# Loading the first feed-forward layer's weights into SBUF that the delta rule has freed, the norm's scale applied in the VectorE copy, and new lists of both stages

**Profile.** One profiled execution on the slowest core, in us unless ns is written; L12 is line 12 of the kernel. 1 busy time (PEld: TensorE's weight loads), 2 busy tenths in 40 slices (PEclk: granted clock), 3 DMA queues, 4 the chain that ended last, 5 costly groups with the idle time before them and its releaser, 6 DMA issues.

```text
span 2422.3 us, 51811 instructions
## 1 busy us (share of the span) xinstructions
PE 2201.4 (91%) x15089; PEld 1757.9 (73%) x15089; DVE 1700.8 (70%) x5026; ACT 1219.0 (50%) x3278; POOL 1215.9 (50%) x1802
## 2 busy tenths in 40 slices
PE   4799999999988569999999999999999999999997
PEld 4688888888877537777777777777777777676765
DVE  3588888888985046767676766667676767777774
ACT  3455555565542025555555555555555555555553
POOL 0545645645544145454454545455555656565653
PEclk9799999999999579999999999999999999999999
DMA  3000000000000500000000000000000000000000
GB/s 96 1 6 6 10 5 5 10 5 5 10 6 10 182 5 1 0 0 0 0 0 0 0 0 0 0 1 6 13 10 13 9 13 9 13 9 13 9 13 9
DMA packets 28454, 30.40 MB, mean 13 GB/s; under 512 B 5353, under 2 KB 27207, under 8 KB 28359
## 3 DMA queue, kind: packets, MB, share of 16 engines
q1 hardware_dynamic: 26632, 28.88, 3.6%
q10 hardware_dynamic: 1728, 0.26, 0.1%
HBM read 20.75 MB, written 8.39 MB: 12 GB/s over the span
## 4 chain that ended last, share of the span: by engine, by line
PE 57%; issue 3%; POOL 2%; DVE 1%; POOLq 0%; DVEq 0%; ACT 0%
PE f_H L1322 13%; PE f_H L1334 7%; PE f_F L1228 7%; PE f_F L1229 7%; PE f_O L1280 5%; PE f_T L1264 5%; PE f_S L1253 4%; PE f_H L1289 3%; PE f_F L1238 2%; PE f_H L1325 1%; POOL f_rstd L1727 1%; PE f_H L1302 1%; DVE f_x L1439 1%; PE f_H L1296 1%; PE f_H L1309 1%
## 5 line engine op out<-in xcount | busy, mean ns | idle before, releaser
L1322 PE MATMUL f_H<-f_zT,r_w 128*128 128x128 f32 x2560 | 331.6, 283 | 2.4 <-ACT f_gel L1607 1.2
L1322 PEld LDWEIGHTS f_H<-f_zT,r_w 128*128 128x128 f32 x2560 | 302.2, 193 | 24.9 <-issue 10.6
L1412 DVE CUSTOM_DVE_ANT_0 f_masked<-r_mask,f_S 128x256 f32<-128x256 f32 x512 | 189.1, 415 | 125.2 <-PE f_S L1253 122.4
L1667 POOL TENSOR_TENSOR f_rot<-f_rc,f_rs 128x512 f32<-128x512 f32 x128 | 162.9, 1273 | 224.7 <-DVE f_rs L1399 221.5
L1579 ACT ACTIVATE f_E<-f_masked,f_nmax 128x256 f32<-128x256 f32 x512 | 255.1, 502 | 40.8 <-DVE f_nmax L1412 39.4
L1432 DVE COPY f_ET<-f_T 128x512 f32<-128x512 f32 x256 | 174.5, 682 | 74.8 <-PE f_T L1264 74.6
L1661 POOL TENSOR_TENSOR f_rn<-f_rf,r_nhalf 128x8 f32<-128x8 f32 x128 | 213.7, 1670 | 10.7
L1228 PE MATMUL f_F<-r_wqkv,f_xT 128*128 128x512 f32 x384 | 199.9, 603 | 1.3 <-DVE f_rs L1399 0.8
L1229 PE MATMUL f_F<-r_wqkv,f_xT 128*128 128x512 f32 x384 | 197.9, 597 | 0.0
L1425 DVE TENSOR_SCALAR f_E<-f_E,f_rsum 128x256 f32<-128x256 f32 x512 | 189.8, 412 | 9.1
L1334 PE MATMUL f_H<-r_w,r_uT 128*128 128x256 f32 x768 | 176.5, 380 | 0.7 <-ACT f_gel L1611 0.5
(11 more groups left out here) (231 smaller groups left out, 5297.9 us busy)
## 6 DMA issues: line engine op xcount, KB each, us to landing
x_norm<-r_X SPq DMA_DIRECT2D x32, 128.0 KB, 1.7
f_xn<-x_norm SPq DMA_DIRECT2D x32, 128.0 KB, 2.1
out_dram<-f_y SPq DMA_DIRECT2D x32, 128.0 KB, 1.7
r_X<-in_x_dram SPq DMA_DIRECT2D x2, 1792.0 KB, 11.1
r_wqkv<-in_wqkv_dram SPq DMA_DIRECT2D x1, 3072.0 KB
r_w<-in_w_dram SPq DMA_DIRECT2D x2, 1364.0 KB, 11.9
r_rope<-in_rope_dram SPq DMA_DIRECT2D x1, 2048.0 KB
r_w<-in_w_dram SPq DMA_DIRECT2D x2, 640.0 KB
```

The lines of the kernel that those rows point to most:

```text
L1322: mm = pe.matmul(bank[:, i * W:(i + 1) * W], w1[:, l, k, cols], zT[:, k, :], start=(k == 0), stop=(k == 1))
L1412: low = dve.tensor_tensor_reduce(masked[g % 2][:, j, :], mask[:, window, :], S[g % 2][:, j * 256:(j + 1) * 256], 1.0, 3e38, ALU.add, ALU.m ...
```

**Old kernel.**

| what | value |
|---|---|
| time, median of 3 runs | 2426.29 us (2419.15 to 2427.78) |
| the profiled execution's own time | 2424.13 us |
| its span in the trace | 2422.3 us |
| busy over the span | PE 91%, DVE 70%, ACT 50%, POOL 50% |
| delta rule, 40 to 740 us: busy | PE 620.53, DVE 588.70, ACT 382.34, POOL 359.59 us; PE clock 0.95 |
| end of the delta rule, 740 to 800 us: busy | PE 40.75, DVE 25.33, POOL 15.89 us; PE clock 0.80 |
| setup, 820 to 840 us | DMA share 0.96, 316 GB/s; DVE 0.94, ACT 0.00 us; PE clock 0.50 |
| start of the feed-forward part, 860 to 900 us | PE busy 28.25 of 40 us; PE clock 0.67, then 0.86 |
| feed-forward part, 1020 to 1700 us: busy | PE 661.84, DVE 470.68, ACT 366.86, POOL 344.61 us; PE clock 1.00 |

**Task.**

```python
x = layernorm(x + delta_attention(x))      # q, k, v by projection, short convolution, silu; chunks of 32; moving average mixed in; rms norm; Wo
x0 = x
for l in range(2):
    h = shift_token(x)                     # second half of the channels comes from the token before
    q, k, v = split(h @ wqkv[l]);  q, k = rotary(l2norm(q) * q_scale[l]), rotary(l2norm(k) * k_scale[l])
    x = x + local_attention(q, k, v) @ wo[l]          # 8 heads of 64, windows of 128, one window back
    h = shift_token(x)
    h = (h - mean(h)) / sqrt(var(h) + 1e-5) * ln_g[l] + ln_b[l]
    a, g = split(h @ w1[l] + b1[l])        # 256 -> 2 x 682
    x = x + (a * gelu(g)) @ w2[l] + b2[l]
return layernorm(x0 + x)
```

**Patch.**

`setup` and the block that clears semaphores are gone. The delta rule's tiles that only its first stages use are taken from the right side of SBUF and given back; the tiles of the feed-forward part's first layer are laid over them. SyncE waits until the last window has left those stages, then issues the loads of layer 0 among the last stores; GpSimd fills the mask and the constants, and clears the old semaphores, ahead of its step for the last window. The second layer's weights have tiles of their own and load at the start of the feed-forward part. `w1` is no longer multiplied by the norm's scale: the copy of the turned norm from PSUM moves from ScalarE (one instruction) to VectorE (two, each with scale and shift), and `b1` is loaded as it is. On VectorE and GpSimd the delta rule gets one more wait at the first doubling. All the lists of both stages are laid out anew.

```diff
-        ORDER_PE = "EDDEEDEEPDDPDPEDPPDPDDDDPDDFEDDEDFDDEDEDFDDFDFDFD"
-        ORDER_DVE = "EFEFFFDFDFDEDFEDDEDDFDDEEFDDFDDDFFDDEFDDEDDFEDDFD"
-        ORDER_ACT = "DEDEDPDFPDFPDEEPDDPFDEFDFEDFDFDFFDF"
-        ORDER_POOL = "DPDDDEDFDDDFDPDEDDFFF"
+        ORDER_PE = "DEDEEDDDPPDPDEPPDDEPDDEPDDFDDEDDFDEEDDEDFDDFDFDDF"
+        ORDER_DVE = "EFEDFDDFFFFDDFDDEFDEDEDFDEDFDEDDFFDEDFDDDEDDFEDDF"
+        ORDER_ACT = "DDDEDPPDFPDEFPEDPEDFDEFDFFEDDFFDDFF"
+        ORDER_POOL = "PPDDDFDDDEDDFDDFDEFFD"
...
+        front.close()
+        ffn_weights(nc, outer, t)
+        def front_over(eng):
+            for b in range(B):
+                eng.wait_ge(*fam_full(NW - 1, 1 + b))
+                eng.wait_ge(*em_ready(NW - 1, b))
+            eng.wait_ge(*est_ready(NW - 1))
...
             for w in range(NW - 3, NW + 1):
+                if w == NW - 1 and fill:
+                    fill()
                 step(w, w % 2)
...
+                        if i == 0:
+                            dve.wait_ge(*C_ready(w - 1, b, NLEV - 1))
...
+                            pool.wait_ge(*C_ready(w - 1, b, NLEV - 1))
...
+            def fill():
+                front_over(pool)
+                pool.memset(t["mask"][:], 0.0).then_inc(filled, 1)
+                pool.memset(t["uT"][:, FULL, :], 1.0).then_inc(filled, 1)
+                for l in range(DEPTH):
+                    pool.memset(t["w1tail"][l][:], 0.0).then_inc(filled, 1)
...
+                for old in old_signals:
+                    pool.sem_clear(old)
...
-            with sp.Fori(0, NW) as w:
+            load_small(sp, a, t)
+            with sp.Fori(0, NW - 2) as w:
                 for b in range(B):
                     store(w, b)
-            sp.wait_ge(stored, 16 * UNITS)
+            front_over(sp)
+            load_front(sp, a, t)
+            for w in (NW - 2, NW - 1):
+                for b in range(B):
+                    store(w, b)
...
 # ffn_layers, TensorE's list
             do(att, scores, 0)
             do(mlp, out_project)
             do(frt, xT_turn)
+            do(att, scores, 1)
             do(mlp, shift_down)
-            do(att, scores, 1)
+            do(att, probs_turn, 0)
             do(mlp, shift_back)
             do(frt, project, 0)
-            do(att, probs_turn, 0)
             do(frt, project, 1)
             do(mlp, z_turn)
             do(att, probs_turn, 1)
+            do(mlp, hidden, 0, 0)
             do(mlp, hidden, 0, 1)
-            do(mlp, hidden, 0, 0)
-            do(att, probs_turn, 2)
             do(frt, project, 2)
-            do(att, attend, 0)
             do(mlp, hidden, 1, 0)
             do(mlp, hidden, 1, 1)
-            do(att, probs_turn, 3)
+            do(att, probs_turn, 2)
             do(frt, qk_turn, 0)
             do(mlp, down, 0)
             do(mlp, down, 1)
             do(frt, qk_turn, 1)
+            do(att, probs_turn, 3)
+            do(att, attend, 0)
             do(att, attend, 1)
...
+        def zT_out(l, w, b):                       # VectorE
+            n = n_of(l, w, b)
+            dve.wait_ge(*h1_full(n, 1))
+            for k in range(2):
+                out = dve.tensor_scalar(zT[:, k, :], H1[:, k * W:(k + 1) * W], ln[:, 0, l, k:k + 1], ln[:, 1, l, k:k + 1],
+                                        ALU.mult, ALU.add)
+            out.then_inc(zT_ready.sem, 1)
...
-        def zT_out(l, w, b):                       # ScalarE
-            n = n_of(l, w, b)
-            act.wait_ge(*h1_full(n, 1))
-            act.activation(zT[:].rearrange("p c k -> p (c k)"), H1[:, 0:2 * W], ACT.Copy)\
-                .then_inc(zT_ready.sem, 1)
...
 # VectorE's list, its first half
             do(att, row_max, 0)
             do(att, row_max, 1)
             do(mlp, residual)
+            do(att, shares, 0)
             do(mlp, stats)
-            do(att, shares, 0)
+            do(att, row_max, 2)
             do(mlp, stats_shifted)
-            do(att, row_max, 2)
+            do(att, probs_out, 0)
             do(att, shares, 1)
             do(mlp, normed)
-            do(att, probs_out, 0)
             do(frt, norm_sum, 0)
+            do(mlp, zT_out)
             do(frt, by_cos, 0)
...
 # ffn_layers, SyncE
+        for out, src in layer_loads([w[1] for w in (wqkv, wo, w1, w2)], a, 1):
+            sp.dma_start(out, src).then_inc(loaded1, 16)
+        sp.wait_ge(t["stored"], 16 * UNITS)
...
-        with ExitStack() as delta:
-            held = delta_layer(nc, delta, t, a, x_norm_dram)
-
-            with nc.Block() as block:
-                @block.gpsimd
-                def _(pool):
-                    for sem in held:
-                        pool.sem_clear(sem)
+        delta_layer(nc, ctx, t, a, x_norm_dram).close()
         with ExitStack() as ffn:
-            t.update(ffn_resident(nc, ffn))
-            setup(nc, ctx, a, t)
-            ffn_layers(nc, ffn, t, x_norm_dram, out)
+            ffn_layers(nc, ffn, t, a, x_norm_dram, out)
```

More of the change, by code:

```diff
@@ L80, in along, with delta_layer @@
     return ap.unsqueeze(2).broadcast_to([ap.shape[0], ap.shape[1], n])
-def setup(nc, sems, a, t):
+def delta_layer(nc, outer, t, a, x_norm_dram):
     with ExitStack() as ctx:
[L88 to L147, removed]
-        @block.gpsimd
-        def _(pool):
[L151 to L210, removed]
@@ L213, in delta_layer, with fb @@
-def delta_layer(nc, sems, t, a, x_norm_dram):
-    with ExitStack() as ctx:
+        front, spent = ExitStack(), ExitStack()
         def sb(name, shape, dt=F32):
             return ctx.enter_context(nc.sbuf_tensor("a_" + name, shape, dt))
+        def fb(name, shape, dt=F32):
+            return front.enter_context(nc.sbuf_tensor("a_" + name, shape, dt, side="right"))
         def pb(name):
             return ctx.enter_context(nc.psum_tensor("a_" + name, [P, 512], F32))
-        held = []
         def sem(name):
-            held.append(sems.enter_context(nc.semaphore("a_" + name)))
-            return held[-1]
+            return outer.enter_context(nc.semaphore("a_" + name))
@@ L239, in signals, with fsem, fsignal, fsignals @@
             return EachSignal([sem(f"{name}{b}") for b in range(B)], per)
+        old_signals = []
+        def fsem(name):
+            old_signals.append(spent.enter_context(nc.semaphore("a_" + name)))
+            return old_signals[-1]
+        def fsignal(name, per=1):
+            return Signal(fsem(name), per)
+        def fsignals(name, per=1):
+            return EachSignal([fsem(f"{name}{b}") for b in range(B)], per)
         def by_pair(name, shape):
             return [[sb(f"{name}{g}{b}", shape) for b in range(B)] for g in range(2)]
-        def each(name, shape):
-            return [sb(f"{name}{b}", shape) for b in range(B)]
+        def each(name, shape, of=sb):
+            return [of(f"{name}{b}", shape) for b in range(B)]
@@ L248, in delta_layer @@
         X, ident, nhalf = t["X"], t["ident"], t["nhalf"]
-        wA = sb("wA", [P, 2, 3 * D])
-        wbeta = sb("wbeta", [P, 2, AH])
-        wmix = sb("wmix", [P, 2, AH])
-        wgate = sb("wgate", [P, 2, P])
-        wdec = sb("wdec", [P, 2, AH])
-        wdecw = sb("wdecw", [P, 2, D])
+        wA = fb("wA", [P, 2, 3 * D])
+        wbeta = fb("wbeta", [P, 2, AH])
+        wmix = fb("wmix", [P, 2, AH])
+        wgate = fb("wgate", [P, 2, P])
+        wdec = fb("wdec", [P, 2, AH])
+        wdecw = fb("wdecw", [P, 2, D])
@@ L257, in delta_layer @@
         woA = sb("woA", [P, 2, D])
         rmsw = sb("rmsw", [P, 1])
-        cw = sb("cw", [P, NF, CK])
-        cmix = sb("cmix", [AH, CK])
-        mbias = sb("mbias", [AH, 1])
-        mhalf = sb("mhalf", [AH, 1])
+        cw = fb("cw", [P, NF, CK])
+        cmix = fb("cmix", [AH, CK])
+        mbias = fb("mbias", [AH, 1])
+        mhalf = fb("mhalf", [AH, 1])
         tables = sb("tables", [P, NLEV + 2, P])
-        xT = sb("xT", [P, B, 2, P])
-        pre = [sb(f"pre{g}", [P, NF, B, CK - 1 + P]) for g in range(2)]
@@ L267, in delta_layer @@
-        prem = [sb(f"prem{g}", [AH, B, CK - 1 + P]) for g in range(2)]
-        conv = [sb(f"conv{g}", [P, NF, B, P]) for g in range(2)]
-        convm = [sb(f"convm{g}", [AH, B, P]) for g in range(2)]
-        th = sb("th", [P, NF, B, P])
-        thm = sb("thm", [AH, B, P])
-        s1 = sb("s1", [P, NF, B, P])
-        s1m = sb("s1m", [AH, B, P])
-        gate = [sb(f"gate{g}", [P, B, P]) for g in range(2)]
-        s2 = sb("s2", [P, 4, B, P])
-        gth = [sb(f"gth{g}", [P, 2, B, P]) for g in range(2)]
@@ L277, in delta_layer @@
-        gam = sb("gam", [P, 2, B, P])
-        inn = sb("inn", [P, 2, B, P])
-        ema = sb("ema", [P, 2, B, P])
-        est = sb("est", [P, 2, B])
-        xw = each("xw", [P, D])
-        beta = each("beta", [P, 2, AH])
+        xT = fb("xT", [P, B, 2, P])
+        pre = [fb(f"pre{g}", [P, NF, B, CK - 1 + P]) for g in range(2)]
+        prem = [fb(f"prem{g}", [AH, B, CK - 1 + P]) for g in range(2)]
+        conv = [fb(f"conv{g}", [P, NF, B, P]) for g in range(2)]
```

(167 more changed lines are left out.)

53 lines of the change are left out of this document (22 added, 31 removed).

**Outcome.** The kernel now needs 1.2% less time.

| what | before | after |
|---|---|---|
| time, median | 2425.47 us (2419.15 to 2427.78, 4 runs) | 2395.45 us (2393.68 to 2398.12, 4 runs) |
| ratio to before, 95% interval | | 0.9881 [0.986, 0.9902] |
| span of the profiled execution | 2422.3 us | 2393.4 us |
| its granted clock, mean | 0.961 | 0.979 |

The kernel became 1.2% faster: 30 us, not the 65 us that were forecast. The spans of the two traces differ by 28.9 us, and they can be cut at the same events in both: the last instruction of the delta rule on VectorE, the first matmul of the feed-forward part, and the first matmul of the output projection of units 1, 33 and 64 (32 units pass through each of the two layers, 64 in all).

A forecast was written before the change was run, and what follows sets the result against it. The prediction saw nothing useful running at the handover and TensorE bounding the feed-forward part. From 2426 us it took 56 for the handover, added 3 for GpSimd's fills, took 12 for the feed-forward part: 2361 us, range 2332 to 2393.

The forecast's parts named there:

- The handover: Between delta rule and feed-forward part: of 63.3 us about 7 us stay, loads hidden; removes 56 us.
- GpSimd's fills ahead of the last step: End of the delta rule: GpSimd's fills and clears there may give 3 us back.
- The steps of the feed-forward part: TensorE, 97% busy, bounds: up to 38 us gained at the token shift, 26 us given back; net 12 us gained.
- its only regular wait: TensorE at the token shift, 0.6 us a unit: eight score matmuls cover it, up to 38 us over 64 units.
- strongest way to a slower time: Lists misfit: copy on VectorE holds TensorE 1.3 us a unit (83 us), delta rule's steps lengthen (24 us): 2442 us.
- The norm's copy: Feed-forward part: one ScalarE instruction becomes two on VectorE; 0.4 us a unit back, 26 us.
- The delta rule: First stage, TensorE idle 79 of 700 us: new lists could win or lose a share; 0, with 20 us either way.

**Why the prediction was wrong.**

**The main cause of the measured outcome.** The kernel became 30 us faster because the gap between the stages shrank from 63.3 to 5.5 us (-58 us) and the delta rule ended 28 us earlier; layer 0 of the feed-forward part gave 11 us more, and layer 1 took 67 back. With every list and the ScalarE copy put back and only the handover kept, the gap was 4.7 us, so that saving is the handover's. And with two lines of the lists put back (VectorE's `finish` behind its last copy of turned probabilities, and GpSimd's rows ahead of its rotary table) the changed kernel took 2347.3 instead of 2395.4 us: these two places cost 48 us. The handover alone wasn't worth its 58 us in the total, though: that kernel took 2412.9 us, 9 less than the 2421.8 us of the kernel before, run beside it, because the norm's copy in two instructions and the down projection's last chunk over 43 rows came with it, and its units were longer by 51 us over both layers.

**The handover: right.** The forecast kept 7 us of the 63.3, allowed 3 us for GpSimd's fills ahead of the last step, and said that the loads would be hidden. The trace shows 5.5 us, with the loads issued at 709 to 731 us and the stage ending at 764.6.

**The steps of the feed-forward part: the step that failed.** The forecast had this part 12 us shorter; it became 57 us longer. It took "its only regular wait", for the token shift, from a stretch of 1020 to 1700 us, nearly all of it layer 0, and spread it "over 64 units". In layer 1 before the change that wait stood in one of 28 units. TensorE waited there 0.8 us a unit, at an earlier place of its list, for the next rows from GpSimd: only layer 1 has the last norm, three more instructions on VectorE and three on GpSimd, and these stand ahead of the rows. So the gain from covering the token shift could be had only in layer 0, while two moves of the new lists lengthened layer 1's own chain. The rotary table ahead of the rows put 0.72 us into it (with that move alone undone the wait fell from 1.6 to 0.9 us and layer 1 by 28.6 us); `finish` ahead of the last copy held `attend` by up to 0.6 us (alone undone: 24.5 us); together 50.0 us, with the units at a lower clock that went with these waits. The forecast's strongest way to a slower time put the misfit into the norm's copy and not here.

The last 17 of the 67 us are not taken apart by a run: with both moves undone a unit of layer 1 is still 0.5 us above before, with the copy's second instruction and the 43 rows in it.

**The norm's copy: right in mechanism, the price somewhat smaller.** Forecast 0.4 us a unit; TensorE waits 0.39 us in each of 64 units. From the first turn of the norm's result to the first hidden matmul, a unit took 0.89 us before and 1.21 after, 0.32 more. With one plain copy in place of the two instructions, scale and shift left out, it took 0.90, and layer 0 fell by 0.30 us a unit. So VectorE instead of ScalarE cost nothing; the second instruction did. With the scale applied in ScalarE's copy (and the old lists) the same stretch took 1.28 us: two instructions of 455 ns in place of one of 383 ns.

**Left out altogether: the shorter last chunk.** Two matmuls a unit over 43 instead of 128 rows look like less work. With 128 rows back, layer 0 fell by 0.32 us a unit (23.40 to 23.08), 10 us in all. In layer 1 another chain ends last: an ordinary unit fell by 0.13 us, more units ran at a lower clock, and the layer's sum stayed. The total changed by 8 us.

**Layer 0 as a whole.** Forecast -12 us for all 64 units, measured -11.0 us for the 32 of layer 0. The wait of 0.6 us went; the copy cost 0.32 and the 43 rows 0.29. These three sum to about nothing, so some 0.4 us a unit came from elsewhere in the new lists. Most of it lies behind the first hidden matmul, in spite of the 43 rows: from there to the unit's end it took 14.67 us before, 15.05 with the old lists in the otherwise changed kernel, and 14.61 after. Which move gave it no run shows.

**The delta rule: mis-sized.** Forecast 0, with 20 us either way; measured -28.3 us. With the old lists put back in the otherwise changed kernel the stage ended at 787.6 us; in the changed kernel and in five others with its lists it ended between 764.0 and 768.0 us. So 20 to 24 us are the lists'. From the start to the end of the stage, before, with the old lists put back, and after (columns: stretch, length, then busy us of PE, PEld, DVE, ACT, POOL, each with its count, and the granted clock, DMA share and GB/s):

```profile
0.00:792.87 792.87, 678.43 (x5088) 622.04 (x5088) 621.29 (x1530) 404.36 (x1169) 378.24 (x666) 0.94 0.04 13
```

```profile
0.00:787.61 787.61, 673.81 (x5088) 617.36 (x5088) 621.94 (x1530) 404.23 (x1169) 381.24 (x673) 0.95 0.07 22
```

```profile
0.00:764.62 764.62, 646.59 (x5088) 594.82 (x5088) 618.85 (x1530) 402.68 (x1169) 388.06 (x673) 0.97 0.07 23
```

TensorE did the same 5088 matmuls in each. Its idle time didn't shrink: 114, 114 and 118 us. What fell is its busy time, by 27 us from the second kernel to the third, and the clock tells most of that: it stood at the lower of its two levels for 92, 80 and 41 us of the stage. In layer 1 a pair of projection matmuls took 1.92 us at the lower level and 1.02 at the upper; by that the 40 us fewer at the lower level are worth nearly 20 us, an estimate; the 5 us between the two kernels with the old lists are of this kind too. So the new lists gained by a clock that fell less often and not by shorter waits, which was no term of the forecast. What in the lists kept the clock up isn't shown.

**How the sum came near.** The forecast was 65 us of gain and the result is 30. The feed-forward part came out 69 us worse than forecast, the delta rule 28 and the handover 5 us better; without the delta rule's unforeseen 28 us the kernel would have been as good as no faster than before.

**What to carry to other kernels.**

Before a wait is priced "per unit", ask the trace for each layer or phase by itself: the same code can end last on another engine where one phase has an extra piece of work. On engines that work in order, everything placed ahead of what the bounding engine asks for next is paid in full once that chain ends last: here 0.72 us of a table that nobody needed yet lengthened an ordinary unit of layer 1 by 0.75 us. And count what a folded weight had saved: with the scale no longer in `w1`, each unit pays 0.3 us for the copy's second instruction.
